# A merged attention and expert pipeline that reads a tile three steps ahead, not six, with moved buffers and filler products

### Which function is being tuned?

```python
h = layernorm(word[ids] + pos + type) * gamma + beta
h = h + attn_A(layernorm(h))     # one head; scores (x wq)(x wk)^T, softmax over the query axis, minus identity;
                                 # value weights are a softmax of wv
h = h + ffn_B(layernorm(h))      # rmsnorm; 16-head attention over a latent of 64; output product and residual;
                                 # rmsnorm; 8 dense experts 256x256 mixed by a softmax gate; residual
h = h + attn_D(layernorm(h))     # 16-head causal attention with rotary embedding
h = h + moe_F(layernorm(h))      # router argmax over 8 experts; down(silu(gate x) * up x), inner width 704
```

### What does the change do?

The merged pipeline starts at step -3: y is tile i+3 (all of the embedding and its two norms), z is i+2 (all of attention A, its two former stages joined in one step), n is i+1. Scores of attention A go to bank 4 in place of bank 0. The buffers of the causal attention move out of W, into a new buffer `causal`, `late` and `v_all`, so that only W[7]'s down part still holds anything that it needs. All gate and up weights and seven down weights are loaded as soon as the merged pipeline has ended; the eighth down weight after the last step. The dense experts' weights get a semaphore of their own, waited for where the experts start. Products whose results nobody reads (`idle`, 128x512 bf16 each) are issued in the last steps of the second pipeline, before and between the routing products, and before `step_f`. Scalar and vector engines follow the same reordering (the vector engine's in part below).

```diff
 
     def carve(e0, shape, parts=P):
         n = int(np.prod(shape))
         at = first[e0]
         first[e0] = at + n
-        count = 3 if e0 else 2
+        count = {0: 2, 2: 3, 5: 2, 7: 1}[e0]
...
-    w_o1 = carve(5, (KD, D))
+    w_o1 = carve(7, (KD, D))
+    o_sb = carve(7, (D,))
+    oT = carve(7, (KD, P))
+    eT = [carve(7, (KD, P)), carve(5, (KD, P))]
+
+    causal = sb("causal", [P, KD * 3 * D + 2 * HD + 5 * D])
+    kept = [0]
+
+    def keep(shape, flat=causal):
+        n = int(np.prod(shape))
+        lo, kept[0] = kept[0], kept[0] + n
+        return split(flat[:, lo:lo + n], shape)
+
+    w_qk1 = keep((KD, 2 * D))
+    w_v1 = keep((KD, D))
+    cosb = keep((HD,))
+    sinb = keep((HD,))
+    xn = [keep((D,)) for _ in range(2)]
+    xT = [keep((KD, P)) for _ in range(2)]
+    en = [keep((D,)), late[:, 6 * D:7 * D]]
+    rot_a = late[:, 0:2 * D].rearrange("p (h d) -> p h d", d=HD)
+    rot_b = late[:, 2 * D:4 * D].rearrange("p (h d) -> p h d", d=HD)
+    ots = late[:, 4 * D:4 * D + 4 * P]
+    EX1 = v_all[:, 0:H * P].rearrange("p (f j n) -> p f j n", f=2, j=4)
+    vaug = [v_all[:, H * P + 2 * D * u:H * P + 2 * D * (u + 1)].rearrange("p (h c) -> p h c", h=H) for u in range(4)]
+
     pos_t = carve(5, (D,))
...
         for e in range(E):
-            load(w_e[:, :, e * D:(e + 1) * D], rows(dr["L0_ffn_We"][e], KD), "wf_in")
+            load(w_e[:, :, e * D:(e + 1) * D], rows(dr["L0_ffn_We"][e], KD), "we_in")
...
         sp.wait_ge(s["c_acc"], B)
-        for e in range(5):
-            load_expert(e)
+        for e in range(E):
+            load_gate_up(e)
+        for e in range(E - 1):
+            load_down(e)
...
         sp.wait_ge(s["e_lgs"], B)
         sp.wait_ge(s["h_upd"], B)
-        sp.wait_ge(s["e_xout0"], 8 * B)
-        sp.wait_ge(s["e_xout1"], 8 * B)
-        for e in range(5, 8):
-            load_expert(e)
+        load_down(E - 1)
...
+            if y is not None:
+                pool.wait_ge(s[f"rows{y % 4}"], 16 * (y // 4 + 1))
+                pool.tensor_tensor(h[:, y, :], h[:, y, :], pos_t, ALU.add).then_inc(s["a_x"], 1)
+                if y + 4 < B:
+                    gather(y + 4)
+                rstd("a0", y % 2, y, 1e-12)
...
 
             def experts(r):
+                if w == 0 and r == 0:
+                    pe.wait_ge(s["we_in"], 16 * E)
                 if r == 0 and due(4 * w):
...
@@ -667,14 +677,9 @@
                 product(b7[:, D:D + E], kt(eT[w % 2]), kt(w_g), "c_lg")
             if w is not None:
                 experts(0)
-            if (q is not None or z is not None) and due(2 * i):
-                pe.wait_ge(s["b_exp"], 2 * i)
-            if q is not None:
-                pe.wait_ge(s["a_uT"], q + 1)
-                if due(q):
-                    pe.wait_ge(s["a_E"], q)
-                product(b0[:, 0:P], kt(xTA[q % 2]), kt(uT[q % 2]), "a_S")
             if z is not None:
+                if due(2 * i):
+                    pe.wait_ge(s["b_exp"], 2 * i)
                 pe.wait_ge(s["a_xn"], z + 1)
...
             if w is not None:
                 experts(1)
-            if q is not None:
-                pe.wait_ge(s["a_vn"], q + 1)
-                if due(q):
-                    pe.wait_ge(s["a_done"], q)
+            if z is not None:
+                pe.wait_ge(s["a_uT"], z + 1)
                 if u is not None:
                     pe.wait_ge(s["b_OT"], u + 1)
-                pe.matmul(b4[:, 0:D], ET[q % 2], vn, start=True, stop=True).then_inc(s["a_O"], 1)
...
+                elif t is not None:
+                    pe.wait_ge(s["b_pad"], t + 1)
+                if due(z):
+                    pe.wait_ge(s["a_done"], z)
+                product(b4[:, D:D + P], kt(xTA[z % 2]), kt(uT[z % 2]), "a_S")
+            if n is not None:
...
+                pe.matmul(b4[:, 0:D], ET[z % 2], vn, start=True, stop=True).then_inc(s["a_O"], 1)
             if w is not None:
                 experts(3)
...
+        def idle(n):
+
+            for _ in range(n):
+                masked(b7, mask_qk)
...
+            if i == B + 2:
+                idle(9)
...
+            if i in (B, B + 1):
+                idle(4)
+            if i == B + 2:
+                idle(5)
...
+            if i == B + 2:
+                idle(4)
...
+            if i == B + 3:
+                idle(13)
...
+        idle(8)
         pe.wait_ge(s["e_lgs"], B)
         pe.wait_ge(s["r_dve"], 6)
...
+        idle(32)
         pe.wait_ge(s["r_hots"], 3)
...
+        pe.wait_ge(s["r_tables"], 1)
+        idle(16)
         pe.wait_ge(s["experts_in"], 16 * 4 * E)
-        pe.wait_ge(s["r_tables"], 1)
         skewed(pe, step_f, NJ, 5)
...
-            t1_, t2, q, z, y, x = (at(i, -k) for k in (1, 2, 3, 4, 5, 6))
+            n, z, y = (at(i, -k) for k in (1, 2, 3))
...
+            if n is not None:
+                if due(n - 1):
+                    dve.wait_ge(s["b_rq"], 3 * (n - 1))
+                dve.wait_ge(s["a_done"], n + 1)
+                stats("b0", h[:, n, :], n % 2, n)
...
-            if q is not None:
-                m = sm[q % 2]
-                dve.wait_ge(s["a_S"], q + 1)
-                dve.tensor_reduce(m[:, 3:4], b0[:, 0:P], AX.X, ALU.max, negate=True).then_inc(s["a_mx"], 1)
-                dve.wait_ge(s["a_mx"], 2 * q + 1)
-                if due(q - 1):
-                    dve.wait_ge(s["a_E"], q - 1)
-                dve.tensor_scalar(m[:, 0:1], m[:, 3:4], SCALE0, None, ALU.mult).then_inc(s["a_mx"], 1)
...
-            if q is not None:
-                dve.wait_ge(s["a_E"], q + 1)
-                if due(q - 1):
-                    dve.wait_ge(s["a_vn"], q - 1)
-                dve.reciprocal(m[:, 2:3], m[:, 1:2]).then_inc(s["a_ri"], 1)
             if t is not None:
                 blocks_of(1)
                 blocks_of(2)
+            if n is not None:
+                rs_ready("b0", n)
+                if due(n - 1):
+                    dve.wait_ge(s["b_T"], n - 1)
+                    dve.wait_ge(s["b_xb"], n - 1)
+                normed(x2[n % 2], h[:, n, :], 3, n % 2, "b_x2")
...
+            if z is not None:
+                m = sm[z % 2]
+                dve.wait_ge(s["a_S"], z + 1)
+                dve.tensor_reduce(m[:, 3:4], b4[:, D:D + P], AX.X, ALU.max, negate=True).then_inc(s["a_mx"], 1)
+                dve.wait_ge(s["a_mx"], 2 * z + 1)
+                if due(z - 1):
+                    dve.wait_ge(s["a_E"], z - 1)
+                dve.tensor_scalar(m[:, 0:1], m[:, 3:4], SCALE0, None, ALU.mult).then_inc(s["a_mx"], 1)
             if y is not None:
+                v = y % 2
+                rs_ready("a0", y)
+                dve.scalar_tensor_tensor(n0, h[:, y, :], mv[0][v][:, 0:1], gam, ALU.subtract, ALU.mult
+                                         ).then_inc(s["a_ng"], 1)
+                dve.wait_ge(s["a_ng"], y + 1)
+                dve.scalar_tensor_tensor(h[:, y, :], n0, rs[0][v][:, 1:2], bet, ALU.mult, ALU.add
+                                         ).then_inc(s["a_h"], 1)
+            if y is not None and i < 0:
                 dve.wait_ge(s["a_h"], y + 1)
                 stats("a1", h[:, y, :], y % 2, y)
...
             if i == -3:
-                dve.wait_ge(s["wf_in"], 16 * 22)
+                value_weights()
+            if z is not None:
+                dve.wait_ge(s["a_E"], z + 1)
+                if due(z - 1):
+                    dve.wait_ge(s["a_vn"], z - 1)
+                dve.reciprocal(m[:, 2:3], m[:, 1:2]).then_inc(s["a_ri"], 1)
+            if z is not None and i < 0:
+                dve.wait_ge(s["a_O"], z + 1)
+                dve.wait_ge(s["a_hv"], z + 1)
+                dve.tensor_tensor(h[:, z, :], b4[:, 0:D], h[:, z, :], ALU.add).then_inc(s["a_done"], 1)
...
+            if z is not None and i >= 0:
+                dve.wait_ge(s["a_O"], z + 1)
+                dve.wait_ge(s["a_hv"], z + 1)
+                dve.tensor_tensor(h[:, z, :], b4[:, 0:D], h[:, z, :], ALU.add).then_inc(s["a_done"], 1)
+            if y is not None and i >= 0:
+                dve.wait_ge(s["a_h"], y + 1)
+                stats("a1", h[:, y, :], y % 2, y)
...
-        for i in range(-5, B):
+        for i in range(-3, B):
             step_ab(i)
```

More of the change, by code:

```diff
@@ L42 @@
     "pads_in small_in ids_in w0_in wf_in w1_in rows0 rows1 rows2 rows3 experts_in "
[L44 removed]
+    "p_set masks ident_b prep fold_ps wa wv_mx wv_ex wv_s we_in wf_s "
     "n_ep n0_st n0_ag n0_rs n1_st n1_ag n1_rs n2_ag n2_rs "
@@ L128, in program @@
     t01 = v_all[:, 0:2 * D].rearrange("p (a d) -> p a d", a=2)
-    first = {0: 0, 2: 0, 5: 0}
+    first = {0: 0, 2: 0, 5: 0, 7: GU}
     def carve(e0, shape, parts=P):
@@ L136, in carve, with split @@
         first[e0] = at + n
-        count = 3 if e0 else 2
+        count = {0: 2, 2: 3, 5: 2, 7: 1}[e0]
         assert first[e0] <= count * WE, first
-        flat = W[:, e0:e0 + count, :].rearrange("p e w -> p (e w)")[0:parts, at:at + n]
```

(160 more changed lines are left out.)

53 lines of the change are left out of this document (removed).

### What did one profiled run look like?

The page is one execution under the profiler, slowest core; times in us unless marked ns, Lnnn a source line. Parts: engine busy times, 40 slices in busy tenths (PEclk is TensorE's granted clock), DMA queues, the critical chain, the costliest instruction groups (busy, mean ns, idle before and its releaser), DMA issues.

```text
span 790.3 us, 16400 instructions
## 1 busy us (share of the span) xinstructions
PE 692.1 (88%) x5850; PEld 482.6 (61%) x5851; DVE 418.3 (53%) x910; ACT 268.2 (34%) x573; POOL 349.2 (44%) x593
## 2 busy tenths in 40 slices
PE   2777999999999999977899999987249999999992
PEld 1655666666666556533677777775127777777772
DVE  4766587878886665525577777643602222222220
ACT  1324444444444333421556555552001111111110
POOL 5863555666544443233444444431032444444431
PEclk9878999999999999989999999975569999999997
DMA  7500000000000000004940000000741111111110
GB/s 207 172 15 8 9 8 10 9 1 2 2 2 1 2 2 2 2 1 138 315 125 29 28 29 29 28 15 27 242 128 34 41 42 51 41 46 53 31 40 8
DMA packets 28052, 39.07 MB, mean 49 GB/s; under 512 B 5645, under 2 KB 21134, under 8 KB 27984
## 3 DMA queue, kind: packets, MB, share of 16 engines
q1 hardware_dynamic: 23904, 27.92, 11.7%
q0 software_dynamic: 4080, 10.23, 4.5%
HBM read 31.72 MB, written 7.21 MB: 49 GB/s over the span
## 4 chain that ended last, share of the span: by engine, by line
PE 69%; DVE 10%; ACT 6%; POOL 6%; issue 4%; DMA 3%; SPq 2%; DVEq 0%; POOLq 0%; ACTq 0%
PE PS L605 23%; PE PS L904 14%; PE PS L919 8%; PE PS L780 5%; PE PS L599 4%; POOL W L528 4%; DVE W L1312 4%; PE PS L801 2%; PE PS L731 2%; PE PS L660 2%; DMA W<-in_downT 2%; ACT W L1095 2%; PE PS L935 2%; DVE W L1203 2%; ACT W L956 2%
## 5 line engine op out<-in xcount | busy, mean ns | idle before, releaser
L605 PE MATMUL PS<-W 128*128 128x256 f32 (+3 forms) x968 | 295.5, 448 | 28.4 <-DMA W<-in_L_attn_wvT 12.0
L605 PEld LDWEIGHTS PS<-W 128*128 128x128 f32 x968 | 162.0, 206 | 104.4 <-issue 53.8
L956 ACT ACTIVATE W<-PS 128x256 f32<-128x256 f32 (+3 forms) x226 | 84.6, 398 | 176.1 <-PE PS L599 73.0
L904 PE MATMUL PS<-W,late 128*128 x368 | 118.1, 465 | 1.8 <-DVE late L1527 1.8
L904 PEld LDWEIGHTS PS<-W,late 128*128 128x128 f32 x368 | 68.9, 193 | 33.7 <-issue 3.7
L599 PE MATMUL PS<-ident,W 128*128 128x128 f32 x288 | 51.9, 298 | 12.1 <-DVE W L1183 9.4
L435 POOL TENSOR_TENSOR rs<-rs,neghalf 128x1 f32<-128x1 f32 x96 | 57.2, 596 | 8.0
L558 POOL DMA_INDIRECT out<-v_all,si x23 | 23.2, 1010 | 81.4 <-DVE v_all L1504 81.4
L599 PEld LDWEIGHTS PS<-ident,W 128*128 128x128 f32 x288 | 36.2, 151 | 33.3 <-issue 17.6
L522 POOL TENSOR_TENSOR pad<-W 128x256 f32<-128x256 f32 x32 | 22.6, 726 | 72.5 <-DVE W L1390 72.5
L1519 DVE TENSOR_TENSOR v_all<-PS,v_all 128x704 f32<-128x704 f32 x23 | 20.5, 892 | 59.1 <-PE PS L904 59.1
(11 more groups left out here) (164 smaller groups left out, 1079.2 us busy)
## 6 DMA issues: line engine op xcount, KB each, us to landing
W<-in_gateT SPq DMA_DIRECT2D x8, 704.0 KB, 11.8
W<-in_upT SPq DMA_DIRECT2D x8, 704.0 KB, 10.9
W<-in_downT SPq DMA_DIRECT2D x8, 448.0 KB, 13.2
W<-in_L_ffn_We SPq DMA_DIRECT2D x8, 256.0 KB, 6.4
W<-in_downT SPq DMA_DIRECT2D x8, 256.0 KB, 11.3
xn_rows<-W SPq DMA_DIRECT2D x16, 128.0 KB, 1.7
h_rows<-h SPq DMA_DIRECT2D x16, 128.0 KB, 1.8
W<-W SPq DMA_DIRECT2D x64, 2.0 KB
```

Source lines behind the costliest of these rows:

```text
L605: ins = pe.matmul(dst, a, b, start=n == 0, stop=n == len(lhsT) - 1)
L904: ins = pe.matmul(PS[:, 1 + 2 * half + n, 0:IH], xsT[u][:, k, :], w, start=k == 0, stop=k == KD - 1)
L956: act.activation(dst, src, ACT.Copy, **k).then_inc(s[sem], 1)
```

### What were the times without the change?

| what | us |
|---|---|
| median of 3 executions (lowest, highest) | 785.98 (783.92, 786.02) |
| the profiled execution, its own time | 792.01 |
| span of the profile | 790.3 |
| TensorE busy (share of span) | 692.1 (88%) |
| VectorE busy | 418.3 (53%) |
| ScalarE busy | 268.2 (34%) |
| GpSimd busy | 349.2 (44%) |
| mean granted TensorE clock | 0.932 |

### What was expected?

TensorE was taken as the limit in the merged pipeline, with four stretches deciding. The terms -13 + 6.6 + 3 - 8 - 6 - 2 = -19.4 us gave 766.6 us, predicted as 767 us, between 753 and 779.

### Did it help?

The changed kernel takes 781.92 us (median of 20 executions, 779.33 to 783.69), the kernel before 787.46 us beside it. The ratio is 0.99 (95% interval 0.988 to 0.992): faster by about 1%, 6 to 9 us by the ratio, 5.5 us between the medians. The forecast was 767 us, 753 to 779: right side, too much gain.

A forecast was written before the change was run, and what follows sets the result against it.

The forecast's parts named there:

- The early expert loads: Start of the expert stage: seven of eight experts' weights come wholly during the second pipeline, part of about 6 us gained.
- The fill: Before the merged pipeline's full steps: three steps instead of six start the first latent product at about 35 us, 13 us earlier.
- What comes back of it: Full steps of the merged pipeline: first attention of two more tiles moves there, costing 3.3 us a tile, 6.6 us.
- stalls of the joined steps: Merged pipeline: vector engine, scalar engine and TensorE chained inside one step, charged 0.2 us a step, 3 us.
- the strongest way to a slower kernel: TensorE waits 1.3 us in 16 full steps (21 us), half-clock fillers delay routing: 790 us; chance of slower 0.07.
- the three terms: Fill and merged pipeline: shorter fill -13 us, two more tiles' attention +6.6 us, joined stages +3 us.
- The clock at the end: Last 35 us of the second pipeline: fillers hold up the clock, 8 us gained less what they overrun.
- The wait for the last weights: Start of the expert stage: TensorE's 11.60 us idle for a down weight shrinks to routing tables and gather, about 6 us gained.
- the first gate and up products at full clock: Start of the expert stage: these products take 6.57 us at a low clock; at full clock 2 us less.

### Why was the prediction wrong?

The changed kernel is faster, by about 1%, mainly because filler products keep TensorE's clock up at the end of the second pipeline and in the routing: 8.3 us in the trace, and without them the time is that of the kernel before (ratio 0.9992, 0.9956 to 1.0029). The weights that no longer arrive last bring 5.7 us, and the same early loads lose 10.2 us in a single step of the second pipeline, where a small store waits behind them. That loss is the main reason why the forecast 19.4 us did not come: the spans of the profiled executions differ by 9.4 us, the medians by 5.5 us. With seven down weights issued one by one behind the stores, the kernel took 772.51 us, 0.9788 of the kernel before (0.9738 to 0.9838), against 0.99 (0.988 to 0.992) as changed.

- **The early expert loads were taken as free: the step that failed.** It was said that seven of the eight experts now come wholly during the second pipeline, and only the gain at the end was counted. The same queue carries the stores of normalized rows. The first store had thirty loads ahead of it instead of twenty; it was issued at 407.08 us (before at 394.13) and took 9.94 us to land. That long landing is not new (11.7 us before, usually 1.7); the late issue is. Its buffer blocked the vector engine for 6.25 us, that blocked TensorE for 5.72 us, and after the gap the clock was at 0.50 for 10 us. The value products of attention, one group a tile, came 20.6 us apart at this place instead of 10.47. With the loads split as before (five experts early, three late) this step was a normal one and the span 3.1 us shorter (ratio 0.9872, 0.9818 to 0.9925, not told apart from the changed kernel's): as issued, the early loads bring no gain that shows.
- **The fill: over-estimated, 13 us forecast, 4.0 us measured** (up to 5.1 us in the traces of the four other kernels with this look-ahead). Half as many steps were taken to be much less time. The first tile's transposes come at 17 us in both kernels (17.74 before, 16.98 after), behind the first loads and that tile's norms. From there the old fill, with attention split over two steps, took 30.1 us to the first latent product. The new one took 26.9 us: by the trace a step now holds a tile's whole chain of attention, 28.42 - 16.98 = 11.4 us long, with TensorE, scalar and vector engine waiting for each other. No run changed this chain.
- **What comes back of it: over-estimated too, and by luck this hides most of the error above.** For two more tiles' attention 6.6 us were charged, and 3 us for stalls of the joined steps; from step 0 to tile 15 the loss was 3.0 us in all. Full steps take 18.26 us with TensorE busy 80.00 of 80 us: the joined stages stall nothing, and the 1.3 us a step that was named as the strongest way to a slower kernel did not come. Together the three terms were forecast at -3.4 us and came out at -1.0 us. Look-ahead and buffers alone, without fillers and with the old split of loads, gave a ratio of 0.997 (0.9943 to 0.9997).
- **The clock at the end: right, in size and in cause.** 8 us were forecast for the fillers; between the fourteenth value product and the first routing product 8.1 us were gained. With the old split of loads, leaving the fillers out made this way 8.2 us longer (41.95 against 33.74 us; ratio of the whole 0.997, 0.9943 to 0.9997, against 0.9872, 0.9818 to 0.9925). With the early loads, leaving them out made it only 5.8 us longer (39.6 against 33.7 us): in that execution the clock fell later, to 0.83 at 520 to 540 us, where the kernel before had 0.64 and the one with the old split 0.59. Why is open; it is not the moved buffers, which the kernel with 41.95 us has too.
- **The wait for the last weights: right.** 6 us forecast, 5.7 us measured from the first routing product to the first gathered tile (22.6 us before, 16.9 after, 21.8 with fillers and the old split); 2 us forecast for the first gate and up products at full clock, 1.9 us measured up to the second tile's.
- **Not forecast: 3.1 us gained early in the second pipeline, of which most is not the change's.** At 380 to 390 us the granted clock was 0.83 in the profiled execution before and 1.00 in the one after, and the second step was 11.98 and 10.46 us long. Two kernels with the new look-ahead and buffers and the old split, which differ only by the fillers that come later, show the same pair: 11.98 and 10.47 us. From the last tile's latent product to the first value product they took 66.58 and 65.16 us, against 66.55 before and 64.97 after. So 2.9 us of difference stand between two executions of the same instructions.

Together: 10.2 us for the stall and 2.4 us for fill and return, less 3.1 us gained unforeseen, make 9.5 of the 10.0 us between the forecast 19.4 and the 9.4 us by which the spans differ; the rest is in tenths over the last stretches. By the medians 3.9 us more are missing. That is how much further the profiled execution of the kernel before lies above its median (4.6 us) than that of the changed kernel (0.7 us); the clock early in the second pipeline may be most of it, which is not shown.

### What carries over to other kernels?

Moving a bulk load earlier is not free because its bytes fit: look at what else is issued on the same queue, and how many buffers stand between a late store and the engine that fills them; issue the bulk in pieces behind the small transfers. Where a pipeline drains into waits, products that nobody reads can hold TensorE's clock; they pay where the real products behind them are on the chain. A shorter look-ahead shortens a fill little where the chain of one tile grows with it: here three steps instead of six saved 4 us. Before a difference of one or two microseconds between two traces is explained, see whether two kernels that are the same up to there differ by as much.

### What was unexpected of the hardware?

- With much traffic ahead, the issuing itself slows: fourteen loads took 23.93 us to issue, 1.7 us each, where one usually takes 0.3 to 0.5 us. The wait of the store was thus made twice: until it was issued (407.08 us, against 388.83 us where the down weights were spread between the stores) and until it landed (9.94 us; 11.7 us in the kernel before, where it was issued at 394.13 us and cost nothing).
- The loads moved 398 GB/s at 380 to 390 us while the value products stood 10.46 us apart (377.98 and 388.44 us), as with idle queues; being moved beside the compute cost nothing by itself.
- A gap of 5.72 us on TensorE cost 10.2 us: in the 10 us behind it, at 420 to 430 us, the clock was 0.50 with the engine busy for 10.00 us, where a step's work otherwise runs at 1.00.
